# Two attention blocks, 64 pairs of graphs on one core: small transposes leave TensorE for DMAs, and every engine gets a new order of work

## The chip, the core and the metric

One core of a Trainium2 chip runs the whole kernel: TensorE (PE), VectorE (DVE), ScalarE (ACT), GpSimd (POOL) and SyncE (SP), which here issues all DMAs. The metric is the device time of one launch in microseconds (us); of several launches the median counts.

## The reference, cut to what matters

There are 128 graphs of 128 nodes with 256 features each, and one adjacency matrix per graph.

```python
h = relu(layernorm(x))                      # layer 0
q, k = split(h @ W_qk.T); v = h @ W_v.T     # 64 + 64 + 256 columns
w = sum((q @ k.T) / 8 * adj, axis=-1)       # one score per node
x = x + softmax(w, over the nodes) * v
h = relu(layernorm(x))                      # layer 1
Xw = h @ Wv + bv
sj, si = Xw @ aw[:256], Xw @ aw[256:]
alpha = adj * exp(leaky_relu(sj[None, :] + si[:, None] + ab))
T = alpha / (sum(alpha, axis=-1) + 1e-12)
H = (h @ Wk[0] + bk[0]) + (T h @ Wk[1] + bk[1]) + (T T h @ Wk[2] + bk[2])
x = x + relu(H)
```

## The kernel before, in words

Two graphs make a pair, and 64 pairs go through a software pipeline. Nodes lie on the 128 partitions. Every float32 matrix is split into a high part (type fp32r) and the rest (`_lo`), and each product is three matmuls: hi x hi, hi x lo, lo x hi.

For one pair the kernel does the following; the lines are those of the profile.

- Layer 0: statistics of `xs` on DVE (L483, L501), `rstd` and `nmr` on POOL (L289 to L318), the normalised `xn0` on ACT (L336), four transposes on PE (L601), the split into `h0_hi` (ACT, L393) and `h0_lo` (DVE, L561), the product with `w0` into bank A (PE, helpers L586 and L591), and its copy `qkvs` (ACT, L371). PE multiplies the transposed adjacency matrix by k (L702), and DVE takes its product with q, summed over columns (L512): one score per node, a column `wcol` on the partitions.
- The softmax runs over the nodes, along a row: PE turns `wcol` into a row (L731), DVE takes the maximum and its negative (L557, L573), ACT the exponentials (L365), DVE the quotient `wprob` (L473, L475). PE turns that back into a column (L609), DVE copies it to `wsm` (L416) and makes `x1s` (L424).
- Layer 1: statistics of `x1s` (L468), the same chain on POOL, `xn1` (ACT, L398), transposes (L601), `h1_hi` (L358), `h1_lo` (L454). PE multiplies by `w2`, which carries two more columns for the logits sj and si, into bank CC (258 columns); ACT saves `p2s` and `p_hi` (L381, L382), POOL makes `p_lo` (L325). PE turns sj into a row on all partitions (L721), ACT takes two exponentials per graph (L388, L389), DVE their maximum, `alpha` and the row sums (L538 to L553), ACT `tnat` (L354). PE transposes it (L662); `tt_hi` and `tt_lo` are its split.
- The two hops: bank DD holds h1 x (w0 | w1) (512 columns, L586 and L591). PE adds T x p2 to its right half (L596); that is saved as `u_hi` (ACT, L374) and `u_lo` (DVE, L488), and PE adds T x u to the left half (L596). DVE adds the bias (`hb`, L520) and makes the output (`x1s`, L568).

What orders the work: each engine runs its own list of instructions in order, and semaphores tie the lists together. `over_steps` walks steps -2 to 67, the middle ones in a hardware loop of four. In step s every engine handles several pairs: layer 0 for pair s, the softmax of s-1, layer 1's first half for s-3 and the hops of s-4. All engines use this one scheme, the first and last steps too; there a part is left out when its pair doesn't exist. SP issues three transfers of 256 KB a step: an `xs`, an `adjs`, an output.

Of the kernel before, what the change touches and what calls it, by code (L numbers as in the profile page):

```python
# [16 lines left out]
RING = 4  # L40
EPS = 1e-5
# [4 lines left out]

class Step(namedtuple("Step", "base j pairs peeled")):


    def has(self, off):  # L50
        return not self.peeled or 0 <= self.base + self.j + off < self.pairs

    def pair(self, off):
        return self.base + (self.j + off)

    def slot(self, off):
        return (self.j + off) % RING

    def done(self, off):

        return self.base + (self.j + off + 1)

    def stepped(self, back=0):

        return self.base + (self.j + 1 - FIRST - back)

    def landed(self, off):

        return self.base * (16 // RING) + 16 * ((self.j + off) // RING + 1)

    @property
    def filling(self):

        return self.peeled and self.base + self.j < RING - 1

    def at(self, number):

        return self.peeled and self.base + self.j == number


FIRST = -2


def over_steps(eng, pairs, step):

    last = pairs + 4
    lo, hi = 2 * RING, (pairs - 3) // RING * RING
    for s in range(FIRST, lo):
        step(Step(s // RING * RING, s % RING, pairs, True))
    with eng.Fori(lo // RING, hi // RING) as turn:  # L90
        for j in range(RING):
            step(Step(turn * RING, j, pairs, False))
    for s in range(hi, last):
        step(Step(s // RING * RING, s % RING, pairs, True))


def build(nc, x, adj2, wqk_t, wv_t, w1v_t, w1_bv, w1_aw, w1_ab, w1_wk, w1_bk, out):
# [16 lines left out]
    with ExitStack() as ctx:  # L114
# [6 lines left out]
        def sem(name):  # L121
# [28 lines left out]
        qkvs = sb("qkvs", [P, 2, G, QKV])  # L150


        stats = sb("stats", [P, 2, G, 6])
        carrier = sb("carrier", [P, 1])
        mv = sb("mv", [P, 2, G, 2])
        vareps, rstd = sb("vareps", [P, 2, G]), sb("rstd", [P, 2, G])
        mr, nmr = sb("mr", [P, 2, G]), sb("nmr", [P, 2, G])
        xn0, xn1 = sb("xn0", [P, G, D]), sb("xn1", [P, G, D])
        h0_hi, h0_lo = sb("h0_hi", [P, C, G, N], F32R), sb("h0_lo", [P, C, G, N], F32R)
        h1_hi, h1_lo = sb("h1_hi", [P, C, G, N], F32R), sb("h1_lo", [P, C, G, N], F32R)  # L160
        qak = sb("qak", [P, G, E])
# [25 lines left out]
        T0t = T0[:, 0:G * N].rearrange("p (g n) -> p g n", g=G)  # L187
# [4 lines left out]
        out_done = [sem(f"out_done{r}") for r in range(RING)]  # L192
        w0_in, fold_in, w01_in, w2_in = sem("w0_in"), sem("fold_in"), sem("w01_in"), sem("w2_in")
        consts, consts2 = sem("consts"), sem("consts2")
        fold_done, e_const_ready, w_hi, w_lo = sem("fold_done"), sem("e_const_ready"), sem("w_hi"), sem("w_lo")
        w2_ready, bk_sum_ready = sem("w2_ready"), sem("bk_sum_ready")
        stats0_ready, stats1_ready, xn0_ready, xn1_ready = (
            sem("stats0_ready"), sem("stats1_ready"), sem("xn0_ready"), sem("xn1_ready"))
        mv_ready, vareps_ready, rstd_ready, mr_ready, norm_ready = (
            sem("mv_ready"), sem("vareps_ready"), sem("rstd_ready"), sem("mr_ready"), sem("norm_ready"))  # L200
# [4 lines left out]
        wt_done, wmax_ready, wbias_ready, wexp_ready = (sem("wt_done"), sem("wmax_ready"), sem("wbias_ready"),  # L205
                                                        sem("wexp_ready"))
        wrec_ready, wprob_ready, wb_done, wsm_ready, x1_ready = (
            sem("wrec_ready"), sem("wprob_ready"), sem("wb_done"), sem("wsm_ready"), sem("x1_ready"))
# [14 lines left out]
        @block.sync  # L223
        def _(sp):
            def load_x(pair, slot):
                sp.dma_start(xs[:, slot], x_pairs[pair]).then_inc(x_in[slot], 16)

            def load_adj(pair, slot):
                sp.dma_start(adjs[:, slot], adj_pairs[pair]).then_inc(adj_in[slot], 16)

            load_x(0, 0)
            sp.dma_start(w0_f[:, :, 0:E2], wqk_t.rearrange("(c p) e -> p c e", p=P)).then_inc(w0_in, 16)
            sp.dma_start(w0_f[:, :, E2:QKV], wv_t.rearrange("(c p) e -> p c e", p=P)).then_inc(w0_in, 16)
            load_x(1, 1)
            sp.dma_start(wvt_f[:, :, :], w1v_t.rearrange("(c p) e -> p c e", p=P)).then_inc(fold_in, 16)
            sp.dma_start(aw_f[:, :, :], w1_aw.rearrange("(c p) t -> p c t", p=P)).then_inc(fold_in, 16)
            sp.dma_start(bv_f[:, :], w1_bv[:, :]).then_inc(fold_in, 16)
            sp.dma_start(ab_f[:, :], w1_ab.rearrange("(a o) -> a o", a=1).broadcast_to([P, 1])).then_inc(fold_in, 16)
            load_x(2, 2)
            wk_v = w1_wk.rearrange("k (c p) e -> k p c e", p=P)  # L240
            for k in range(2):
                sp.dma_start(w01_f[:, :, k * D:(k + 1) * D], wk_v[k]).then_inc(w01_in, 16)
            sp.dma_start(bk_f[:, :], w1_bk[:, :]).then_inc(fold_in, 16)
            sp.dma_start(w2_f[:, :, 0:D], wk_v[2]).then_inc(w2_in, 16)
            load_adj(0, 0)

            def step(st):
                if st.has(3) and st.has(0):
                    if st.has(-1):
                        sp.wait_ge(x1_ready, st.done(-1))  # L250
                    load_x(st.pair(3), st.slot(3))
                if st.has(1) and st.has(0):
                    if st.has(-3):
                        sp.wait_ge(alpha_ready, st.done(-3))
                    load_adj(st.pair(1), st.slot(1))
                if st.has(-4):
                    sp.wait_ge(y_ready, st.done(-4))
                    sp.dma_start(out_pairs[st.pair(-4)], x1s[:, st.slot(-4)]).then_inc(out_done[st.slot(-4)], 16)

            over_steps(sp, PAIRS, step)  # L260
            for r in range(RING):
                sp.wait_ge(out_done[r], 16 * (PAIRS // RING))

        @block.gpsimd
        def _(pool):
# [11 lines left out]
            def step(st):  # L277
                if st.at(1):

                    pool.wait_ge(w_hi, 2)  # L280
                    pool.tensor_tensor(out=w01_lo[:, :, :], in0=w01_f[:, :, :], in1=w01_hi[:, :, :].bitcast(F32),
                                       op=ALU.subtract).then_inc(w_lo, 1)
                    pool.wait_ge(w_hi, 3)
                    pool.tensor_tensor(out=w2_lo[:, :, :], in0=w2_f[:, :, :], in1=w2_hi[:, :, :].bitcast(F32),
                                       op=ALU.subtract).then_inc(w_lo, 1)
                if st.has(2) or st.has(-2):

                    pool.wait_ge(mv_ready, st.stepped())
                    pool.tensor_tensor(out=vareps[:, :, :].rearrange("p l g -> p (l g)"),  # L289
                                       in0=mv[:, :, :, 1].rearrange("p l g -> p (l g)"),  # L290
                                       in1=eps_c[:, :], op=ALU.add).then_inc(vareps_ready, 1)
                if st.has(-3):

                    if st.at(3):
                        pool.wait_ge(e_const_ready, 3)
                    pool.wait_ge(p2_saved, st.done(-3))
                    pool.tensor_tensor(out=b1[:, :], in0=p2s[:, :, SI], in1=e_const[:, :].broadcast_to([P, G]),
                                       op=ALU.add).then_inc(b1_ready, 1)
                    pool.wait_ge(b1_ready, st.done(-3))
                    pool.tensor_tensor(out=b2[:, :], in0=b1[:, :], in1=slope_c[:, :],  # L300
                                       op=ALU.mult).then_inc(bias_ready, 1)
# [19 lines left out]
                if st.has(-3):  # L321
# [450 lines left out]
```

## Time and profile before

| what | value |
|---|---|
| median of 3 runs (lowest, highest) | 657.61 us (656.88, 658.45) |
| the profiled execution: its time, its span | 658.15 us, 656.3 us |
| PE, DVE, ACT, POOL busy, share of the span | 97%, 85%, 78%, 33% |
| DMA packets' time, share of 16 engines | 25.0% |
| granted TensorE clock, mean | 0.993 of full speed |

The span runs from the first to the last instruction; the execution's own time is 1.85 us longer. Busy time of PE overlaps from one matmul to the next, so its work is read from the starts of successive matmuls, not from their durations.

### The profile page before, as it was taken

How to read it: one execution, taken by the hardware profiler on the slowest of the kernel's cores; microseconds unless marked ns; L12 is line 12 of the kernel's file. 1: busy time of each engine (PE TensorE's matmuls, PEld its weight loads, DVE VectorE, ACT ScalarE, POOL GpSimd, SP SyncE). 2: the span in 40 equal slices, each digit the busy share in tenths (PEclk: the TensorE clock that was granted, in tenths of full speed). 3: DMA queues.
4: the chain of work that ended last, by engine and by line, in shares of the span. 5: the costliest groups of instructions: out<-in, count | busy, mean ns of one | idle time of the engine just before them, and what ended most of it. 6: DMA issues, size and time to landing. Idle time of an engine off the chain costs nothing.

```text
span 656.3 us, 14737 instructions
## 1 busy us (share of the span) xinstructions
PE 638.7 (97%) x4272; PEld 590.3 (90%) x4272; DVE 554.9 (85%) x2190; ACT 509.6 (78%) x1220; POOL 214.5 (33%) x476
## 2 busy tenths in 40 slices
PE   7799999999999999999999999999999999999995
PEld 7589999999999999999999999999999999999874
DVE  3678888888888888888888888888888888888874
ACT  3587888888888878788888888887878888888762
POOL 3442333233233233233323323323323322332340
PEclk8999999999999999999999999999999999999998
DMA  6212322321222222222232232223122223222101
GB/s 184 65 49 82 96 73 74 96 80 64 96 84 70 86 96 64 80 96 71 73 96 80 64 96 82 68 90 95 64 81 96 67 77 96 79 65 81 37 29 49
DMA packets 54442, 52.03 MB, mean 79 GB/s; under 512 B 3731, under 2 KB 54422, under 8 KB 54422
## 3 DMA queue, kind: packets, MB, share of 16 engines
q1 hardware_dynamic: 54422, 51.79, 25.0%
q8 instruction: 9, 0.15, 0.1%
q14 instruction: 11, 0.09, 0.0%
HBM read 35.00 MB, written 16.78 MB: 79 GB/s over the span
## 4 chain that ended last, share of the span: by engine, by line
PE 93%; ACT 2%; DVE 1%; POOL 1%; SPq 1%; DMA 1%; issue 1%; POOLq 0%; DVEq 0%; ACTq 0%
PE DD L586 17%; PE DD L596 14%; PE A L586 14%; PE CC L586 9%; PE DD L591 9%; PE T L601 8%; PE A L591 7%; PE CC L591 5%; PE A L702 4%; PE A L721 2%; PE T L662 2%; PE CC L731 1%; PE T L609 1%; DMA bk_f<-w_bk_dram 1%; POOL rstd L309 1%
## 5 line engine op out<-in xcount | busy, mean ns | idle before, releaser
L289 POOL TENSOR_TENSOR vareps<-mv,eps_c 128x4 f32<-128x4 f32 x68 | 13.6, 200 | 318.7 <-DVE mv L501 318.7
L586 PE MATMUL DD<-w_hi,h_hi 128*128 128x512 f32 x256 | 106.8, 417 | 0.0
L325 POOL TENSOR_TENSOR p_lo<-p2s,p_hi 128x512 fp32r<-128x512 f32 x64 | 76.6, 1197 | 77.6 <-DVE alpha L545 77.6
L586 PE MATMUL DD<-w_lo,h_hi 128*128 128x512 f32 x256 | 100.9, 394 | 0.0
L586 PE MATMUL A<-w_hi,h_hi 128*128 128x384 f32 x256 | 92.7, 362 | 0.0
L371 ACT ACTIVATE qkvs<-A 128x768 f32<-128x768 f32 x64 | 52.1, 813 | 45.5 <-PE A L591 45.5
L586 PE MATMUL A<-w_lo,h_hi 128*128 128x384 f32 x256 | 86.9, 340 | 0.0
L591 PE MATMUL DD<-w_hi,h_lo 128*128 128x512 f32 x256 | 80.7, 396 | 0.0
L601 PE MATMUL T<-ident,xn 128*128 128x128 f32 x512 | 76.9, 273 | 1.2 <-ACT xn L398 1.0
L398 ACT ACTIVATE xn<-x1s,nmr,rstd 128x256 f32<-128x256 f32 x128 | 71.6, 627 | 3.3 <-POOL nmr L318 3.3
L601 PEld LDWEIGHTS T<-ident,xn 128*128 128x128 f32 x512 | 61.5, 141 | 11.6 <-issue 2.7
L591 PE MATMUL A<-w_hi,h_lo 128*128 128x384 f32 x256 | 71.1, 359 | 0.5 <-DVE h_lo L561 0.5
L309 POOL TENSOR_TENSOR rstd<-vareps,mhalf 128x4 f32<-128x4 f32 x68 | 69.1, 1017 | 0.7
L336 ACT ACTIVATE xn<-xs,nmr,rstd 128x256 f32<-128x256 f32 x128 | 69.3, 590 | 0.0
L388 ACT ACTIVATE e<-A,b 128x128 f32<-128x128 f32 x128 | 47.3, 369 | 25.5 <-PE A L721 24.7
L586 PE MATMUL CC<-w_hi,h_hi 128*128 128x258 f32 x256 | 66.9, 283 | 0.1
L586 PE MATMUL CC<-w_lo,h_hi 128*128 128x258 f32 x256 | 66.6, 281 | 0.0
L520 DVE TENSOR_TENSOR hb<-DD,bk_sum 128x256 f32<-128x256 f32 x128 | 53.9, 422 | 8.6 <-PE DD L596 2.9
L488 DVE TENSOR_TENSOR u_lo<-DD,u_hi 128x512 fp32r<-128x512 f32 x64 | 44.3, 692 | 17.6 <-ACT u_hi L374 17.6
L591 PEld LDWEIGHTS DD<-w_hi,h_lo 128*128 128x128 f32 x256 | 48.0, 188 | 11.6
L586 PEld LDWEIGHTS DD<-w_hi,h_hi 128*128 128x128 f32 x256 | 48.2, 188 | 9.8 <-DVE hb L520 0.8
L586 PEld LDWEIGHTS DD<-w_lo,h_hi 128*128 128x128 f32 x256 | 48.3, 189 | 8.6
(98 smaller groups left out, 1840.7 us busy)
## 6 DMA issues: line engine op xcount, KB each, us to landing
xs<-x_dram SPq DMA_DIRECT2D x64, 256.0 KB, 2.6
adjs<-adj_dram SPq DMA_DIRECT2D x64, 256.0 KB, 2.6
out_dram<-x1s SPq DMA_DIRECT2D x64, 256.0 KB, 2.2
w_f<-w_wk_dram SPq DMA_DIRECT2D x3, 256.0 KB, 5.3
w_f<-wv_t_dram SPq DMA_DIRECT2D x1, 256.0 KB, 4.3
wvt_f<-w1v_t_dram SPq DMA_DIRECT2D x1, 256.0 KB
w_f<-wqk_t_dram SPq DMA_DIRECT2D x1, 128.0 KB, 2.6
aw_f<-w_aw_dram SPq DMA_DIRECT2D x1, 2.0 KB
```

The lines of the kernel that those rows point to most:

```text
L309: pool.tensor_tensor(out=rstd[:, :, :].rearrange("p l g -> p (l g)"), in0=vareps[:, :, :].rearrange("p l g -> p (l g)"), in1=mhalf[:, :], ...
L325: pool.tensor_tensor(out=p2_lo[:, :, :], in0=p2s[:, :, 0:D], in1=p2_hi[:, :, :].bitcast(F32), op=ALU.subtract).then_inc(p2_lo_ready, 1)
L336: last = act.activation(xn0[:, g], xs[:, st.slot(1), g], ACT.Identity, bias=nmr[:, 0, g:g + 1], scale=rstd[:, 0, g:g + 1])
L371: act.activation(qkvs[:, st.j % 2], A[:, :, 0:QKV], ACT.Copy).then_inc(qkv_saved, 1)
L388: act.activation(e1[:, g], A[:, g, 0:N], ACT.Exp, bias=b1[:, g:g + 1])
L398: last = act.activation(xn1[:, g], x1s[:, st.slot(-2), g], ACT.Identity, bias=nmr[:, 1, g:g + 1], scale=rstd[:, 1, g:g + 1])
L488: dve.tensor_tensor(out=u_lo[:, :, :], in0=DD[:, :, D:2 * D], in1=u_hi[:, :, :].bitcast(F32), op=ALU.subtract).then_inc(u_lo_ready, 1)
L520: dve.tensor_tensor(out=hb[:, g], in0=DD[:, g, 0:D], in1=bk_sum[:, :], op=ALU.add).then_inc(hb_ready[g], 1)
L586: nc.tensor.matmul(out_, h_hi[:, c, g], w[:, c], start=(c == 0 and n == 0), stop=False)
L591: last = nc.tensor.matmul(out_, h_lo[:, c, g], w_hi_[:, c], start=False, stop=stop and c == C - 1)
L596: return nc.tensor.matmul(out_, t[:, g], v[:, g], start=False, stop=stop, **group)
L601: last = nc.tensor.transpose(out_[:, c, g], src[:, g, c * P:(c + 1) * P], ident[:, :])
```

## The change

The row of scores, the column of the softmax and the row of logits are no longer made by PE for most pairs. SP issues six small DMAs per pair instead: two turn `wcol` into `wrow` (one per graph), two turn `wprob` into `wsm`, one writes the column sj to a DRAM scratch (`sj_dram`), one reads it back as a row onto all partitions (`sj`). PE still does the first two for pairs 0 to 3, 62 and 63, and the logits for pairs 62 and 63. DVE no longer copies `wsm`, and takes the negative maximum in one instruction, with the scale of the scores folded in earlier.

The pipeline gets longer: the hops of a pair end in step p+5. For that many buffers become deeper (`qkvs` and `h1` four, `p2s`, `wcol`, the statistics two), and the output has a buffer of its own, `ys`. The statistics of the two layers become separate chains on DVE and POOL. Each engine has three lists now: `fill` for the first pairs, `step`, which the loop repeats from pair 5, and `drain` for the last.

```diff
+SOFTMAX_ON_PE = (0, 1, 2, 3, 62, 63)
+LOGITS_ON_PE = (62, 63)
 @block.sync
+def scores_to_rows(p):
+    sp.wait_ge(w_ready, p.done())
+    for g in range(G):
+        sp.dma_start(wrow[g:g + 1, p.slot(2)], wcol[:, p.slot(2), g:g + 1]).then_inc(rows_in, 16)
+def softmax_to_columns(p):
+    sp.wait_ge(wprob_ready, p.done())
+    for g in range(G):
+        sp.dma_start(wsm[:, p.slot(2), g:g + 1], wprob[g:g + 1, p.slot(2)]).then_inc(cols_in, 16)
+def logits_out(p):
+    sp.wait_ge(p2_saved, p.done())
+    sp.dma_start(sj_dram[p.slot(2)].rearrange("g n -> n g"), p2s[:, p.slot(2), :, SJ], ...
+def logits_in(p):
+    sp.wait_ge(sj_out, p.turned(LOGITS_ON_PE, 16))
+    sp.dma_start(sj[:, p.slot(2)],
+                 sj_dram[p.slot(2)].rearrange("(o g) n -> o g n", o=1).broadcast_to([P, G, N])
+                 ).then_inc(sj_in, 16)
+def store_y(p):
+    sp.wait_ge(y_ready, p.done())
+    sp.dma_start(out_pairs[p.index], ys[:, p.slot()]).then_inc(out_done[p.slot()], 16)
 @block.gpsimd
+def step(p):
+    logit_bias(p.at(-3)); split_p2(p.at(-4)); normalise0(p.at(2)); normalise1(p.at(-1))
 @block.scalar
+def step(p):
+    split_u(p.at(-5)); softmax_exp(p.at(-1)); norm_x1(p.at(-2)); transition(p.at(-4))
+    split_h1(p.at(-2)); save_qkv(p); split_p2(p.at(-3)); split_h0(p.at(1))
+    split_transition(p.at(-4)); exps(p.at(-3)); save_p2(p.at(-2)); norm_x(p.at(2))
 @block.vector
+def step(p):
+    score_bias(p.at(-1)); row_norm(p.at(-4)); split_u(p.at(-5)); softmax(p.at(-1))
+    statistics0(p.at(2)); add_bias(p.at(-5), 0); add_bias(p.at(-5), 1); make_y(p.at(-5))
+    split_h1(p.at(-2)); moments0(p.at(2)); scores(p); make_x1(p.at(-1))
+    split_transition(p.at(-4)); statistics1(p.at(-1)); edge_max(p.at(-3)); moments1(p.at(-1))
+    split_h0(p.at(1)); edge_weights(p.at(-3))
 @block.tensor
-nc.tensor.transpose(T1[:, 0:N], wprob[:, :], ident[:, :]).then_inc(wb_done, 1)
-last = nc.tensor.transpose(A[:, g, 0:N], p2s[:, g, SJ:SJ + 1].broadcast_to([P, P]), ident[:, :])
-nc.tensor.transpose(CC[:, 1, 0:N], wcol[:, :], ident[:, :]).then_inc(wt_done, 1)
+def fill(p):
+    transpose_xn0(p[0]); fold_logit_weights(); qkv_hi(p[0], 0); qkv_lo(p[0], 0); qkv_second(p[0])
...
+def step(p):
+    qkv_hi(p, 0); qkv_lo(p, 0); qkv_second(p); first_hop(p.at(-5), 0); first_hop(p.at(-5), 1)
+    transpose_xn1(p.at(-2)); transpose_xn0(p.at(1)); first_weights(p.at(-4), 0); adjacency_k(p)
+    transpose_transition(p.at(-4)); third_weight(p.at(-2)); first_weights(p.at(-4), 1)
+    second_hop(p.at(-4))
+def drain(p):
...
+    second_hop(p[4]); logits_to_rows(p[6]); first_hop(p[4], 0); transpose_xn1(p[7])
...
+    first_weights(p[6], 0); first_weights(p[6], 1); second_hop(p[6]); first_hop(p[6], 0)
+    transpose_transition(p[7]); first_hop(p[6], 1); first_weights(p[7], 0); first_weights(p[7], 1)
+    second_hop(p[7]); first_hop(p[7], 0); first_hop(p[7], 1)
```

In the diff calls that stand on lines of their own are joined with semicolons, and the indices of waits on buffers two pairs back are left out.

PE, in the hardware loop of the kernel before, from the product with the adjacency matrix to the first matmul of `w0|w1`:

```order
L702 MATMUL A<-qkvs,adjs 128x64 x2
L609 MATMUL T<-ident,wprob 128x128
L596 MATMUL DD<-u_hi,tt_hi 128x256
L596 MATMUL DD<-u_hi,tt_lo 128x256
L596 MATMUL DD<-u_lo,tt_hi 128x256
L596 MATMUL DD<-u_hi,tt_hi 128x256
L596 MATMUL DD<-u_hi,tt_lo 128x256
L596 MATMUL DD<-u_lo,tt_hi 128x256
L721 MATMUL A<-ident,p2s 128x128 x2
L613 REGISTER_ALU
L601 MATMUL T<-ident,xn 128x128 x4
L731 MATMUL CC<-ident,wcol 128x128
```

PE, in the loop of the changed kernel, from the first hop (T x u) to the product with the adjacency matrix and the transposes of `tnat`:

```order
L1058 MATMUL DD<-u_lo,tt_hi 128x256
L1063 MATMUL T<-ident,xn 128x128 x4
L1067 REGISTER_ALU
L1063 MATMUL T<-ident,xn 128x128 x4
L1050 MATMUL DD<-w_hi,h_hi 128x512
L1050 MATMUL DD<-w_lo,h_hi 128x512
L1050 MATMUL DD<-w_hi,h_hi 128x512
L1050 MATMUL DD<-w_lo,h_hi 128x512
L1054 MATMUL DD<-w_hi,h_lo 128x512 x2
L1103 MATMUL A<-qkvs,adjs 128x64 x2
L1158 MATMUL T<-ident,tnat 128x128 x2
L1050 MATMUL CC<-w_hi,h_hi 128x258
```

The transposes of `wprob`, `p2s` and `wcol` are gone from the loop, the two groups of four transposes of `xn` stand side by side, and one graph's `w0|w1` product lies between them and the adjacency product.

SP, one step in the loop of the changed kernel:

```order
L263 DMA adjs<-adj_dram 128x2x256
L281 DMA wsm<-wprob 128x1x1 x2
L293 REGISTER_ALU
L294 DMA sj<-sj_dram 128x256
L300 ISA
L300 DMA out_dram<-ys 128x2x256
L270 REGISTER_ALU
L272 DMA wrow<-wcol 1x128x1 x2
L258 ISA
L258 DMA xs<-x_dram 128x2x256
L288 REGISTER_ALU
L289 DMA sj_dram<-p2s 128x2x1
```

Three issues a step have become nine, in one order, and each waits for its own data while those behind it stand.

DVE, part of one step in the loop of the changed kernel, from the scores to the next step's maximum:

```order
L803 SCALAR_TENSOR_TENSOR qak,wcol<-A,qkvs 128x64 x2
L842 SCALAR_TENSOR_TENSOR x1s<-qkvs,wsm,xs 128x256 x2
L786 TENSOR_TENSOR tt_lo<-T,tt_hi 128x256
L751 BN_STATS stats<-x1s 128x6 x2
L869 TENSOR_TENSOR emax<-e 128x256
L767 MEMSET carrier 128x1
L769 BN_AGGR mv<-stats 128x2 x2
L775 SCALAR_TENSOR_TENSOR h_lo<-T,h_hi 128x512
L878 SCALAR_TENSOR_TENSOR alpha,rsum<-emax,adjs 128x128 x2
L816 REGISTER_ALU
L818 TENSOR_REDUCE wbias<-wrow 2x1
```

The maximum (`wbias`) now reads `wrow`, which a DMA fills, and it stands at the head of a step, with everything else of that step behind it.

## Rows read from the trace of the kernel before

**Rows 1.** The page: the span and its instructions.
```profile
span 656.3 us, 14737 instructions
```
**Rows 2.** Windows: busy of PE, PEld, DVE, ACT, POOL; granted clock, DMA share, GB/s.
```profile
58.73:611.62 552.89, 552.89 (x3763) 516.96 (x3762) 487.66 (x1935) 449.38 (x1085) 179.87 (x400) 1.00 0.25 80
```
**Rows 3.** Timeline of PE, one step: start, duration (us), line, output<-inputs.
```profile
304.69 0.28 PE L586 MATMUL CC<-w_hi,h_hi 128*128 128x258 f32 x1
...
306.13 0.55 PE L702 MATMUL A<-qkvs,adjs 128*128 128x64 f32 x4
306.52 0.28 PE L609 MATMUL T<-ident,wprob 128*128 128x128 f32 x1
...
307.35 0.38 PE L721 MATMUL A<-ident,p2s 128*128 128x128 f32 x2
...
308.35 0.39 PE L586 MATMUL DD<-w_lo,h_hi 128*128 128x512 f32 x1
...
310.92 0.60 PE L601 MATMUL T<-ident,xn 128*128 128x128 f32 x4
```
**Rows 4.** Chain of waits, the first 60 us: start, duration, what.
```profile
6.27 4.48 DMA bk_f<-w_bk_dram
...
12.97 1.58 PE A L586 x4
...
18.39 0.39 DVE qak L512 x4
...
27.47 0.21 POOL vareps L289
...
29.42 1.10 ACT xn L398 x2
...
30.66 0.63 PE T L601 x4
```
**Rows 5.** Timeline: the first transposes of PE.
```profile
7.92 0.66 PE L601 MATMUL T<-ident,xn 128*128 128x128 f32 x4 [0.18 <-ACT xn L336]
```
**Rows 6.** Chain of waits, from 600 us on.
```profile
621.21 0.45 PE T L601 x4
...
649.52 0.61 ACT u_hi L374
...
650.90 1.57 PE DD L596 x6
```
**Rows 7.** DMA issues of the whole span: KB each, us from issue to landing.
```profile
xs<-x_dram SPq DMA_DIRECT2D x64, 256.0 KB, 2.6
...
out_dram<-x1s SPq DMA_DIRECT2D x64, 256.0 KB, 2.2
```
**Rows 8.** DMA issues between 2 and 13 us.
```profile
xs<-x_dram SPq DMA_DIRECT2D x3, 256.0 KB, 5.1
```
**Rows 9.** Timeline of SP, one issue.
```profile
308.64 0.37 SPq L226 DMA_DIRECT2D xs<-x_dram  x1
```
**Rows 10.** Groups by line, 100 to 600 us: count, busy (us), mean (ns) of one.
```profile
L424 DVE SCALAR_TENSOR_TENSOR x1s<-qkvs,wsm,xs 128x256 f32<-128x256 f32 x104 | 45.4, 478 | 0.0
...
L468 DVE BATCH_NORM_STATS2 stats<-x1s 128x6 f32<-128x256 f32 x104 | 38.6, 413 | 0.0
...
L538 DVE TENSOR_TENSOR emax<-e 128x256 f32<-128x256 f32 x51 | 21.7, 426 | 11.6 <-ACT e L389 11.6
...
L365 ACT ACTIVATE wexp<-CC,wbias 2x128 f32<-2x128 f32 x51 | 17.5, 343 | 0.0
...
L557 DVE TENSOR_REDUCE wmax<-CC 2x1 f32<-2x128 f32 x51 | 13.1, 257 | 0.0
```
**Rows 11.** Timeline of DVE: the output near the end of the run.
```profile
638.15 1.57 DVE L568 SCALAR_TENSOR_TENSOR x1s<-hb,x1s 128x512 f32<-128x512 f32 x1
```
**Rows 12.** Timeline of POOL at the same time: `p_lo`.
```profile
637.97 1.20 POOL L325 TENSOR_TENSOR p_lo<-p2s,p_hi 128x512 fp32r<-128x512 f32 x1 [0.73 <-DVE alpha L545]
```
**Rows 13.** Timeline of DVE: the output in the middle of the run.
```profile
340.38 0.79 DVE L568 SCALAR_TENSOR_TENSOR x1s<-hb,x1s 128x512 f32<-128x512 f32 x1
```

More of the change, by code:

```diff
@@ L81, with at, exists, number @@
-FIRST = -2
-def over_steps(eng, pairs, step):
-    last = pairs + 4
+SOFTMAX_ON_PE = (0, 1, 2, 3, 62, 63)
+LOGITS_ON_PE = (62, 63)
+class Pair(namedtuple("Pair", "base j pairs peeled")):
+    def at(self, off):
+        return Pair(self.base, self.j + off, self.pairs, self.peeled)
+    def exists(self, off=0):
+        return not self.peeled or 0 <= self.base + self.j + off < self.pairs
+    def number(self, *numbers):
+        return self.peeled and self.base + self.j in numbers
+    @property
+    def index(self):
+        return self.base + self.j
+    def slot(self, ring=RING):
+        return self.j % ring
+    def done(self, off=0):
+        return self.base + (self.j + off + 1)
+    def landed(self):
+        return self.base * (16 // RING) + 16 * (self.j // RING + 1)
+    def turned(self, on_pe, each):
+        if self.peeled:
+            return each * len([q for q in range(self.index + 1) if q not in on_pe])
+        return self.base * each + each * (self.j + 1 - len([q for q in on_pe if q < 2 * RING]))
+    def nth(self, on_pe):
+        return on_pe.index(self.index) + 1
@@ L241, in _ @@
[L241 to L258, printed above, removed]
@@ L261, in _ @@
+            over_pairs(sp, PAIRS, fill, step, drain)
             for r in range(RING):
@@ L330, in _, with split_w0, split_w2 @@
+            over_pairs(pool, PAIRS, fill, step, drain)
         @block.scalar
         def _(act):
[L332 to L334 removed]
+            def split_w0():
+                act.wait_ge(w0_in, 32)
+                act.activation(w0_hi[:, :, :], w0_f[:, :, :], ACT.Copy).then_inc(w0_hi_ready, 1)
+            def split_w2():
+                act.wait_ge(w2_in, 16)
+                act.activation(w2_hi[:, :, 0:D], w2_f[:, :, 0:D], ACT.Copy).then_inc(w2_hi_ready, 1)
@@ L402, in _, with norm_x1, split_h0 @@
-            over_steps(act, PAIRS, step)
+            def norm_x1(p):
+                act.wait_ge(norm1_ready, p.done())
+                if p.exists(-1):
+                    act.wait_ge(tr1_done, p.done(-1))
+                for g in range(G):
+                    last = act.activation(xn1[:, g], x1s[:, p.slot(), g], ACT.Identity,
+                                          bias=nmr1[:, p.slot(2), g:g + 1], scale=rstd1[:, p.slot(2), g:g + 1])
+                last.then_inc(xn1_ready, 1)
+            def split_h0(p):
+                act.wait_ge(tr0_done, p.done())
+                if p.exists(-1):
+                    act.wait_ge(qkv_done, p.done(-1))
+                act.activation(h0_hi[:, :, :, :], T0h, ACT.Relu).then_inc(h0_hi_ready, 1)
@@ new lines, in softmax_exp, with transition @@
+            def softmax_exp(p):
+                act.wait_ge(wbias_ready, p.done())
+                if p.exists(-1):
+                    act.wait_ge(wprob_ready, p.done(-1))
+                rows = rows_bank(p)[0] if p.number(*SOFTMAX_ON_PE) else wrow[:, p.slot(2)]
+                act.activation(wexp[:, :], rows, ACT.Exp, bias=wbias[:, :], scale=1.0,
+                               accum_out=wden[:, :]).then_inc(wexp_ready, 1)
+            def transition(p):
+                act.wait_ge(rinv_ready, p.done())
+                if p.exists(-1):
+                    act.wait_ge(tt_done, p.done(-1))
+                for g in range(G):
+                    last = act.activation(tnat[:, g], alpha[:, g], ACT.Copy, scale=rinv[:, g:g + 1])
+                last.then_inc(t_ready, 1)
@@ L404, in _ @@
+            over_pairs(act, PAIRS, fill, step, drain)
         @block.vector
@@ new lines, in step @@
+            def step(p):
+                score_bias(p.at(-1))
+                row_norm(p.at(-4))
+                split_u(p.at(-5))
+                softmax(p.at(-1))
+                statistics0(p.at(2))
+                add_bias(p.at(-5), 0)
+                add_bias(p.at(-5), 1)
+                make_y(p.at(-5))
+                split_h1(p.at(-2))
+                moments0(p.at(2))
+                scores(p)
+                make_x1(p.at(-1))
+                split_transition(p.at(-4))
+                statistics1(p.at(-1))
+                edge_max(p.at(-3))
+                moments1(p.at(-1))
+                split_h0(p.at(1))
+                edge_weights(p.at(-3))
@@ L580, in _ @@
+            over_pairs(dve, PAIRS, fill, step, drain)
         @block.tensor
@@ new lines, in qkv_second, with adjacency_k @@
+            def qkv_second(p):
+                qkv_hi(p, 1)
+                qkv_lo(p, 1).then_inc(qkv_done, 1)
+            def adjacency_k(p):
+                pe.wait_ge(adj_in[p.slot()], p.landed())
+                pe.wait_ge(qkv_saved, p.done())
+                for g in range(G):
+                    last = nc.tensor.matmul(A[:, g, AK:AK + E], adjs[:, p.slot(), g, 0:N],
+                                            qkvs[:, p.slot(), g, E:E2], start=True, stop=True)
+                last.then_inc(adjk_done, 1)
@@ new lines, in logits_to_rows @@
+            def logits_to_rows(p):
+                pe.wait_ge(p2_saved, p.done())
+                if p.number(PAIRS - 2):
+                    pe.wait_ge(h0_lo_ready, PAIRS)
+                    pe.wait_ge(x1_ready, p.done())
+                else:
+                    pe.wait_ge(exps_ready, p.done(-1))
+                for g in range(G):
+                    last = nc.tensor.transpose(logit_rows(p, g), p2s[:, p.slot(2), g, SJ:SJ + 1].broadcast_to([P, P]),
+                                               ident[:, :])
+                last.then_inc(sjt_done, 1)
@@ L746 @@
+            over_pairs(pe, PAIRS, fill, step, drain)
 def kernel(x, adj, L0_gnn_W_qk, L0_gnn_W_v, L1_gnn_Wv, L1_gnn_bv, L1_gnn_aw, L1_gnn_ab, L1_gnn_Wk, L1_gnn_bk):
```

1294 lines of the change are left out of this document (882 added, 412 removed).

## Prediction

> **What bounds the kernel now.** I read the page first, then windows over the stages, then PE's timeline of one step, the chain of waits at both ends, and last the DMA issues and the other engines' durations. The span is 656.3 us [rows 1]. In the middle PE never stops: from 58.73 to 611.62 us it is busy for all of 552.89 us at the full clock, while DVE has 88% and ACT 81% [rows 2]. That stretch is 57 steps, so a step is 552.89 / 57 = 9.70 us, all of it matmuls back to back. What PE no longer does in a step is time gained, until another engine or a transfer is late.
>
> PE's work by the starts of successive matmuls [rows 3]: from 308.35 to 310.92 lie 11 matmuls of 512 columns, 0.234 each, so `w0|w1` is 12 x 0.234 = 2.80. From 307.35 to 308.35 lie seven transposes (two of `p2s`, four of `xn`, one of `wcol`) and one such matmul: (1.00 - 0.234) / 7 = 0.11 a transpose. From 306.52 to 307.35 lie the `wprob` transpose and the first hop: 0.83 - 0.11 = 0.72 a hop. The `w2` product takes 306.13 - 304.69 = 1.44, the adjacency product 0.39. Fourteen transposes are 1.54, and the rest, 9.70 - 1.54 - 2.80 - 1.44 - 1.44 - 0.39 = 2.09, is the layer-0 product.
>
> With 64 pairs PE has 64 x 9.70 = 620.8 us of work. The other 35.5 us lie at the ends. From 621.21 on, where only layer 1 of the last pairs is left, PE has three times xn1 transposes, `w2`, logits and `w0|w1` (0.44 + 1.44 + 0.22 + 2.80 = 4.90) and four times the transition's transposes and two hops (0.22 + 1.44 = 1.66), with one last `wprob` 21.4 us. It ends at 650.90 + 1.57 = 652.5 [rows 6], 31.3 later, so 9.9 are lost in the drain. The tail from there to the end is 3.8, and the fill has lost 35.5 - 9.9 - 3.8 = 21.8.
>
> **The change, part by part.** *The transposes.* Four go from a step: 4 x 0.11 = 0.44, so a step of PE alone becomes 9.26. Over 64 pairs that is 28.2; the six pairs whose softmax stays on PE keep 0.22 each and the two whose logits stay keep 0.22, 1.8 together. Net -26.4, with PE's work then 594.4. Whether all of it arrives depends on two loops between engines, and on DVE.
>
> *DVE.* It has 0.88 x 9.70 = 8.56 of busy time a step [rows 2], loses one copy and one small multiplication, and gains a memset. At 9.26 that is 92% at most, so it isn't the bound by its sum, but has only 0.7 us to spare for waits.
>
> *The scores' row.* In PE's new order the xn1 transposes start 2.09 + 0.72 = 2.81 into a step, and the adjacency product ends at 2.81 + 0.88 + 1.40 + 0.39 = 5.48. From there the scores go out, and the maximum made of them stands at the head of DVE's next step; ACT's exponential stands ahead of `norm_x1`, on which the next xn1 transposes wait. There are 9.26 + 2.81 - 5.48 = 6.59 us for that way. It takes scores 0.39 [rows 4], SP's first issue 0.37 [rows 9], the second's landing L, maximum 0.26 and exponential 0.34 [rows 10], `xn1` until PE starts 30.66 - 29.42 = 1.24 [rows 4], and some 0.5 for five hand-overs (estimate): 3.1 + L. PE therefore doesn't feel it until L is over 3.5. The trace has no landing of so small a transfer. From below I take the 2.2 us of an output, from above the 5.1 of a load whose rings are full in the first microseconds [rows 7, 8]. I take 2.6, a load in the steady state: it is the nearest row in kind, with the queue as quiet as here, and its 256 KB carry more descriptors for each engine than a column of 128 numbers. So 0.9 to spare. Queued behind the maximum are DVE's whole step, and ACT's exponential and normalisation; PE's first hop and transposes wait for these.
>
> The Trainium skill (DMA: Bandwidth & Descriptors, "Rules for kernel authors") speaks against the change: a strided last dim becomes one descriptor per element, and a transpose should not be made by a plain DMA with a rearranged access pattern, for which it gives a factor of 19. No row here shows such a transfer, and what matters here is not bandwidth but one latency; if the rule reached so far, it would be the third rival below.
>
> *The other transfers.* The softmax column has from DVE's quotient early in a step to `make_x1` behind the scores; the logits go out at a step's end and come back in the next, ahead of the exponentials, with SP's waits between. Nine issues are 9 x 0.37 = 3.3 us of 9.26. I cost these at nothing; the cover is the rest of the step, and with L at 5.1 it is gone for the softmax column too.
>
> *The second normalisation.* Behind the scores DVE does `make_x1` (2 x 0.48), `tt_lo` (as `emax`, the same size, 0.43), the statistics (2 x 0.41) and `emax` (0.43) [rows 10], and the moments, some 0.2: with the scores 3.2. POOL's chain and ACT until PE starts took 30.66 - 27.47 = 3.19 [rows 4]. With hand-overs that is 6.5 to 6.6 of the same 6.59: the tightest place in the step. Consecutive instructions overlap a little at their ends, so the true sum is lower. I take 0.02 us of waits a step, 1 us in all.
>
> *Port of DVE and POOL.* Near the end the output on DVE takes 1.57 when it starts beside `p_lo` on POOL, 0.79 when it mostly misses it [rows 11 to 13]: 0.78 for a collision. In the new order `p_lo` follows POOL's second normalisation, beside the statistics and the bias, just ahead of the output `make_y`. I cost it at nothing, up to 0.78 a step if it slips. The Trainium skill (SBUF — State Buffer, "Who interferes with whom") says that a DVE instruction with two SBUF inputs waits for a GpSimd instruction that reads SBUF, whichever came first holding the port; the rows agree with it, and by it the new neighbours of `p_lo` (one SBUF input each) should not wait, which is the cost of nothing.
>
> *Fill.* PE's first product waited for the last of the folding constants until 10.75 and began at 12.97 [rows 4], though its first transposes started at 7.92 [rows 5]. Now SP issues that load ahead of the big weights, and PE folds only the logit weights before it: start near 9.6, so 3.4 less. Products and `w2` of the early pairs are interleaved instead of standing in fixed steps; I give that 1.6 more. Fill 21.8 - 5.0 = 16.8; bounds 0 and 8 of gain.
>
> *Drain.* The last pairs are laced into each other. What the list can't cover is the wait from a second hop to the first, 650.90 - 649.52 = 1.38 [rows 6]: it stands bare for pairs 60, 62 and 63, 4.1, and I add 1.1 for the rest. Drain 5.2 instead of 9.9; bounds 0 and 7 of gain. The tail stays at 3.8.
>
> Sum: 594.4 + 16.8 + 5.2 + 3.8 + 1.0 = 621.2 of span. The profiled execution takes 658.15, 1.85 more than its span, and the median is 0.54 below it: 621.2 + 1.85 - 0.54 = 622.5. I say 622.
>
> **The rivals.** *1. Only the transposes count:* fill and drain lose as much as before, since the longer pipeline has more pairs to lead in and out. For it: the early pairs are bound by chains of waits, not by PE [rows 4]. Against it: the start 3.4 us earlier. 622 + 5.0 + 4.7 = 632.
>
> *2. The step becomes bound by DVE, POOL and ACT:* the tight second normalisation, or a collision of 0.78, makes it 9.4 to 9.9. For it: no slack in that way, and DVE at 92%. Against it: POOL's chain meets mostly DVE work with one SBUF input. At +0.35 over 57 steps 622 + 20 = 642; at +0.6 it is 656.
>
> *3. Slower: the small transfers land late.* If L is over 3.5, each step grows by L - 3.5, and PE waits ahead of its xn1 transposes. It is slower than before from (657.6 - 622) / 57 = 0.62 a step, that is from L = 4.1. At 5.1 a step is 10.9 and the run 622 + 57 x 1.6 = 713. For it: three small transfers stand in one queue with 256 KB loads, 128 descriptors each, none ever timed here. Against it: 2.2 and 2.6 us for far more bytes [rows 7].
>
> **How the numbers follow.** The forecast (616 to 628) has 0.54, rival 1 (628 to 635) 0.13, rival 2 (635 to 655) 0.16, rival 3 0.13, and 0.04 that fill and drain gain still more (below 616). The range 612 to 645 holds all but most of rival 3, the upper part of rival 2 and a little of the last: about 0.8. A change within 0.2% (1.3 us, what a measurement of this kernel can't tell from none) would need rival 2 or 3 to hit 657.6 by chance: 0.01. Faster 0.86, slower 0.13.
>
> **What would show it.** In the profile after: a period of 9.26 to 9.3 us between the transposes of successive steps; PE without idle time in the loop; the small transfers landing under 3 us after issue; DVE idle ahead of the scores, waiting for PE's adjacency product, and not ahead of `wbias`; the first layer-0 product near 9.6; PE idle only three times between the hops of the last pairs. I am wrong if PE waits ahead of the xn1 transposes for `xn1` in each step (the second loop, if POOL's chain ended last; the first, if the row of scores did), or if DVE is idle ahead of `wbias` for a DMA.

## The result, and the profile after

The changed kernel takes 1121.63 us (median of 4 runs, 1117.19 to 1126.88), the kernel before beside it 657.28 (656.88 to 658.45). The ratio is 1.704 (95% interval 1.699 to 1.709): far slower, where 622 was forecast.

The page, its span, busy time, clock slices, and the landings of the DMAs (the counterpart of [rows 1] and [rows 7]; for `adjs`, `wsm` and `sj_dram` the page gives no landing):

```profile
span 1125.1 us, 16189 instructions
...
PE 756.9 (67%) x4032; PEld 690.3 (61%) x4032; DVE 522.6 (46%) x2120; ACT 515.0 (46%) x1221; POOL 265.8 (24%) x718
...
PEclk9877868778778778788787887887877878878788
...
out_dram<-ys SPq DMA_DIRECT2D x64, 256.0 KB, 4.6
sj<-sj_dram SPq DMA_DIRECT2D x62, 128.0 KB, 4.5
wrow<-wcol SPq DMA_DIRECT2D x116, 0.5 KB, 2.0
```

No engine is near its limit now. The rows of scores land in 2.0 us, sooner than the 2.6 of the prediction. Windows, with the columns of [rows 2]: the middle, and two pieces of one step:

```profile
517.20:522.60 5.40, 0.00 (x0) 0.00 (x0) 0.00 (x0) 0.04 (x1) 0.84 (x3) 0.75 0.23 16
522.60:526.50 3.90, 3.90 (x18) 3.90 (x19) 2.74 (x14) 1.55 (x5) 0.01 (x1) 0.50 0.45 90
100.00:1000.00 900.00, 608.82 (x3245) 557.38 (x3244) 420.72 (x1724) 416.70 (x993) 210.33 (x573) 0.80 0.27 53
```

For 5 us of a step PE, DVE and nearly everything stand; then, after it has stood, PE works at a granted clock of 0.50, that is at 1.2 GHz. The DMA engines' busy share is 0.27 [rows 2 has 0.25]: the rings are not full of bytes, yet everything waits. What for, the list of waits says (200 to 900 us, some 40 steps; total, times, longest):

```profile
PEld A L1103 <- DMA adjs<-adj_dram: 242.8, 40, 6.9
PE A L1103 <- DMA adjs<-adj_dram: 225.4, 40, 6.5
...
ACT e L597 <- DMA sj<-sj_dram: 8.0, 11, 1.4
```

PE waits 5.6 us a step for the adjacency load; ACT, the reader of the logits, hardly waits for them.

SP's own waits, same stretch:

```profile
SPq L294 <- DMA sj_dram<-p2s: 195.4, 39, 7.5
SPq L272 <- DVE qak L803: 130.6, 40, 4.2
```

And one step in SP's timeline (issues; the columns are those of [rows 9]), with PE's at the same time below it:

```profile
510.04 0.36 SPq L289 DMA_DIRECT2D sj_dram<-p2s  x1
510.51 0.41 SPq L263 DMA_DIRECT2D adjs<-adj_dram  x1
513.38 1.17 SPq L281 DMA_DIRECT2D wsm<-wprob  x2
519.52 0.34 SPq L294 DMA_DIRECT2D sj<-sj_dram  x1
...
527.39 0.36 SPq L289 DMA_DIRECT2D sj_dram<-p2s  x1
```

```profile
505.26 1.12 PE L1103 MATMUL A<-qkvs,adjs 128*128 128x64 f32 x4 [5.53 <-DMA adjs<-adj_dram]
...
516.13 0.63 PE L1054 MATMUL DD<-w_hi,h_lo 128*128 128x512 f32 x2
522.61 1.11 PE L1103 MATMUL A<-qkvs,adjs 128*128 128x64 f32 x4 [5.85 <-DMA adjs<-adj_dram]
```

Read it as a loop. At 510.04 the column of logits goes out to DRAM, 256 numbers of 4 bytes, 1 KB. SP is let go by its landing only at 519.52, 9.5 us later. The adjacency load issued 0.5 us behind it reaches PE at 522.61, 12.1 us after its issue. From there PE's adjacency product and `w2`, at half clock, and ACT's copy take until the next write at 527.39: 12.57 + 4.78 = 17.35 us, the whole step, where [rows 3] had 9.70. So the reading is: the write is slow, and the load behind it in the queue is late with it. The experiments test it.

### The profile page after: what moved, and what is told of

Read it like the earlier page. It is cut to its first block and busy times, and to the rows that moved or that the text cites. A ratio compares the mean times of both kernels' runs of the same rounds, so it can differ in the third digit from the quotient of the medians.

```text
span 1125.1 us, 16189 instructions
## 1 busy us (share of the span) xinstructions
PE 756.9 (67%) x4032; PEld 690.3 (61%) x4032; DVE 522.6 (46%) x2120; ACT 515.0 (46%) x1221; POOL 265.8 (24%) x718
## 5 line engine op out<-in xcount | busy, mean ns | idle before, releaser
L1103 PE MATMUL A<-qkvs,adjs 128*128 128x64 f32 x256 | 68.4, 420 | 319.4 <-DMA adjs<-adj_dram 318.4
L1103 PEld LDWEIGHTS A<-qkvs,adjs 128*128 128x128 f32 x256 | 57.5, 312 | 344.9 <-DMA adjs<-adj_dram 343.1
L803 DVE SCALAR_TENSOR_TENSOR qak<-A,qkvs 128x64 f32<-128x64 f32 x128 | 23.9, 222 | 396.8 <-PE A L1103 396.8
L562 ACT ACTIVATE tt_hi<-T 128x256 fp32r<-128x256 f32 x64 | 24.5, 383 | 399.2 <-PE T L1158 397.3
L394 POOL TENSOR_TENSOR var<-mv,eps_c 128x2 f32<-128x2 f32 x64 | 12.5, 195 | 496.4 <-DVE mv L769 496.4
L1050 PE MATMUL CC<-w_hi,h_hi 128*128 128x258 f32 x256 | 112.4, 441 | 0.9 <-DVE h_lo L781 0.9
L1050 PE MATMUL CC<-w_lo,h_hi 128*128 128x258 f32 x256 | 103.1, 404 | 0.0
L1050 PEld LDWEIGHTS CC<-w_hi,h_hi 128*128 128x128 f32 x256 | 82.3, 321 | 1.3 <-issue 1.2
L1050 PEld LDWEIGHTS CC<-w_lo,h_hi 128*128 128x128 f32 x256 | 82.0, 320 | 0.0
L1054 PE MATMUL CC<-w_hi,h_lo 128*128 128x258 f32 x256 | 76.2, 396 | 0.0
L376 POOL TENSOR_TENSOR var<-mv,eps_c 128x2 f32<-128x2 f32 x64 | 13.2, 207 | 263.1 <-DVE mv L760 263.1
```

What stands on the lines that cost most here:

```text
L376: pool.tensor_tensor(out=var0[:, r], in0=mv0[:, r, :, 1], in1=eps_c[:, 0:G], op=ALU.add).then_inc(var0_ready, 1)
L394: pool.tensor_tensor(out=var1[:, r], in0=mv1[:, r, :, 1], in1=eps_c[:, 0:G], op=ALU.add).then_inc(var1_ready, 1)
L562: act.activation(tt_hi[:, :, :], T1t, ACT.Copy).then_inc(tt_hi_ready, 1)
L803: last = dve.scalar_tensor_tensor(out=qak[:, g], in0=A[:, g, AK:AK + E], scalar=SCORE, in1=qkvs[:, p.slot(), g, 0:E], op0=ALU.mult, op1=AL ...
L1050: nc.tensor.matmul(out_, h_hi[:, c, g], w[:, c], start=(c == 0 and n == 0), stop=False)
L1054: last = nc.tensor.matmul(out_, h_lo[:, c, g], w_hi_[:, c], start=False, stop=stop and c == C - 1)
```

## The experiments

Theory A was that the write of the column into DRAM is slow by itself and blocks the queue behind it, and that the rest of the change does what was forecast. Rivals were SP's wait for the landing, small element-wise DMAs in general, and the new orders.

**The logits back on PE.** Only the logits' DMAs are undone, with two matmuls a pair more on PE; scores and softmax still go by DMA.

```diff
-logits_in(p.at(-3))
...
-logits_out(p.at(-2))
...
-third_weight(p.at(-2))
+third_weight(p.at(-2), p.at(-3))
```

`third_weight` now turns the logits of the pair p-3 between its two graphs.

> The changed kernel with only the logits turned back to PE for all 64 pairs (two transposes a pair, 0.22 us); scores and softmax still go by four small DMAs a pair, and the orders stay but for the place of those transposes. Theory A (the element-wise write of the logits into DRAM, 256 pieces of 4 bytes, takes some 9 us on the rings, and the adjacency load behind it lands 12 us after its issue): the step falls from 17.35 to 9.5 to 9.7 us, the run to 635 to 650 us. Rival B (any of the small element-wise transfers clogs the queue, or SP's waits in order do): four of the six remain, the run stays over 800. Rival C (the new orders themselves can't go as fast): 9.9 us a step or more, 660 or more.

Measured: 644.73 us (644.41 to 644.97), ratio 0.981 (0.979 to 0.983). So what makes the run slower than before lies in the logits' DMAs; for the four small transfers left, PE, DVE and ACT don't wait between 100 and 550 us. Landings there: 2.0 us for `wrow` and `wsm`, 2.7 for `adjs`.

**The logits over a row in SBUF.** The column first becomes a row on one partition by two element-wise transfers; that row is written to DRAM in one piece and read back to all partitions.

```diff
-sp.dma_start(sj_dram[p.slot(2)].rearrange("g n -> n g"), p2s[:, p.slot(2), :, SJ], ...)
+for g in range(G):
+    sp.dma_start(sjrow[0:1, p.slot(2), g], p2s[:, p.slot(2), g, SJ:SJ + 1])
+...
+sp.dma_start(sj_dram[p.slot(2)].rearrange("(o g) n -> o g n", o=1), sjrow[0:1, p.slot(2)])
```

> The changed kernel, its logits still by DMA, but in three moves: the column goes to a row in SBUF by two element-wise transfers of 128 numbers (as the scores do), the row goes to the DRAM scratch in one contiguous transfer, and is read back to all partitions as before. Two more issues a step on SP, no element-wise write into DRAM. Theory A (only the 4-byte writes into DRAM are slow): step 9.3 to 9.8 us, run 622 to 655. Rival B (small element-wise transfers clog whatever their target): six such transfers a step and a longer chain, 1000 or more.

Measured: 660.71 us (658.33 to 662.66), ratio 1.004 (1.002 to 1.006), over the 622 to 655 of theory A. The same numbers, in two transfers of 128, land in SBUF in 2.0 us. The row now comes late by way of one transfer more: ACT waits for it 0.85 us a step (100 to 550 us):

```profile
ACT e L610 <- DMA sj<-sj_dram: 40.1, 47, 1.8
```

A step takes (537.8 - 101.1) / 45 = 9.70 us, as before the change. A collision of DVE and POOL (below) is in this run too, and no run parts the two.

**The write by itself, and its spacing.** Into the kernel before, a write of 256 constants per pair, each pair to its own place, ahead of the adjacency load, for which nobody waits. Then the numbers further apart, or half of them.

```diff
+scratch = nc.dram_tensor("scratch", [PAIRS, G, N], F32, kind="Internal").ap()
...
+sp.dma_start(scratch[st.pair(-3)].rearrange("g n -> n g"), ccol[:, :], ...)
 load_adj(st.pair(1), st.slot(1))
```

This is the one with 4 bytes between them. The others have a scratch of `[PAIRS, N, G, d]` with d of 128, 16, 4 and 2 and write to its first elements, 4 d bytes apart; the half writes `ccol[:, 0:1]` into `[PAIRS, N]`.

> The kernel before, and ahead of each adjacency load one more transfer that nobody waits for: a constant column pair (128 x 2 numbers) written element by element into the DRAM scratch, each pair at its own 1 KB. Theory A: the adjacency load lands about 12 us after its issue instead of 2.6, PE waits some 5 us a step, the run is 900 to 1000. Rival D (the write is only slow to answer, and the harm in the changed kernel came from SP standing in its wait): adjacency load at 3 to 4 us, run 657 to 665.

> As the one before, but each number goes to a DRAM place 512 bytes from the next. If the writes are slow because 128 of them fall into the same 512 bytes and are done one after another, this is fast: adjacency load at 3 to 4 us, run 657 to 670. If each small write into DRAM costs by itself, it is as slow as the dense one: 900 to 1000.

> The kernel before with the same write of 256 numbers per pair that nobody waits for, each number now 64 bytes from the next (it was 4 in the slow one and 512 in the quick one). Theory A (numbers that share 512 bytes of DRAM hinder each other): eight share 512 bytes, so the write is still slow: adjacency loads behind it land in 4 to 10 us, the run takes 680 to 1080 us. Rival C (only numbers that share the same 64 bytes hinder each other): it is as quick as at 512 bytes: landing under 3.2 us, run 655 to 662 us.

> The kernel before with half of the dense write: 128 numbers per pair instead of 256, 4 bytes apart, into 512 bytes of its own for each pair. Theory A (the numbers are written one after the other, each for about 9.5 us / 256 = 37 ns, for all queues together): the write takes about 4.7 us, adjacency loads land about 5 to 6 us after issue, which is about 2.5 to 3 later than before; the step grows by that or less, and the run takes 660 to 850 us. Rival D (the cost is per transfer and not per number, a fixed turn-around of such a write): loads land in about 10 us, the run takes about 1080 us.

> The kernel before with the write of 256 numbers per pair that nobody waits for, 16 bytes apart: four of them share each 64 bytes. At 4 bytes apart (16 share) an adjacency load behind it landed in 10.5 us, with half as many numbers in half the space in 9.7, at 64 bytes in 3.2. Theory E (numbers in the same 64 bytes are written one after the other, different 64 bytes beside each other; so (10.5 - 3.2) / 15 = 0.49 us for each further number in them): landing 3.2 + 3 x 0.49 = 4.7 us, run 657 to 720. Rival F (all or nothing: any sharing of 64 bytes costs the whole): landing 9 to 10.5 us, run over 1000 us.

> The same with the numbers 8 bytes apart: eight share each 64 bytes. Theory E: landing 3.2 + 7 x 0.49 = 6.6 us, run 700 to 900. Rival F: landing 9 to 10.5 us, run over 1000 us.

| numbers, distance | how many in 64 bytes | the write lands | `adjs` behind it | run (one each) |
|---|---|---|---|---|
| 256, 512 bytes | 1 | 1.9 | 2.9 | 658.73 |
| 256, 64 bytes | 1 | 2.1 | 3.2 | 656.97 |
| 256, 16 bytes | 4 | 2.9 | 4.1 | 658.75 |
| 256, 8 bytes | 8 | 4.2 | 6.2 | 752.39 |
| 128, 4 bytes | 16 | not shown | 9.7 | 1031.4 |
| 256, 4 bytes | 16 | not shown | 10.5 | 1080.36 |

Lines for 256 numbers from the pages' lists of landings and the list of waits (100 to 550 us): 4 bytes apart, then 64:

```profile
adjs<-adj_dram SPq DMA_DIRECT2D x64, 256.0 KB, 10.5
```

```profile
PE A L709 <- DMA adjs<-adj_dram: 127.5, 27, 5.5
```

```profile
adjs<-adj_dram SPq DMA_DIRECT2D x64, 256.0 KB, 3.2
...
scratch<-ccol SPq DMA_DIRECT2D x60, 1.0 KB, 2.1
```

Three things follow. Nobody needs to wait for the write: alone it makes 1080 of the 1122 us, so SP's wait is not the cause (the forecast for it, 900 to 1000, was too low). It is neither the number of writes nor their 4 bytes: 256 of them 64 bytes apart are quick. Half of them, as dense, are nearly as slow as all (9.7 against 10.5), which I had not expected: theory A's 37 ns a number, 660 to 850 us, failed there. The theory that numbers in the same 512 bytes hinder each other (680 to 1080 us at 64 bytes apart) failed too: there eight share 512 bytes. What counts is how many fall into one small stretch of DRAM. If that stretch is 64 bytes, each further number in it adds (4.1 - 3.2) / 3 = 0.30 to (10.5 - 3.2) / 15 = 0.49 us, and different stretches go on side by side. That is theory E, whose forecasts of 4.7 and 6.6 came near the 4.1 and 6.2 measured. The runs don't tell 64 bytes from another small length, nor what the chip does in that time. Nor did any run issue the load from another engine's queue, so whether only what stands behind the write in the same queue is late isn't shown.

**The row read out of SBUF to all partitions.** As the version over a row, but the row is read 128 times from its one partition, without DRAM.

```diff
...
+row = sjrow[0:1, p.slot(2)].rearrange("o g n -> o (g n)")
+sp.dma_start(sj[:, p.slot(2)].rearrange("p g n -> p (g n)"), row.unsqueeze(1).broadcast_to([1, P, G * N]))
```

> The changed kernel with its row of logits made inside SBUF: two transfers turn the column into a row on one partition (as the scores already go), and one transfer reads that row 128 times over and writes it to all partitions. DRAM isn't touched, and the write and the read of the scratch are gone. Theory A (only the crowded 4-byte write into DRAM was slow; all the rest of the change does what the prediction said): adjacency loads land in 2.6 to 3, the row in 2 to 4 us after its issue, ACT no longer waits for it as it did with the way over DRAM (40.1 us of waits in 450), and the run takes 622 to 645 us, a step of 9.3 to 9.6. Theory B (element-wise or repeated transfers inside SBUF cost as much as the write to DRAM, here because one partition is read 128 times): the row lands in over 6 us, the loads behind it too, and the run is over 680 us.

Measured: 852.73 us (850.22 to 855.15), ratio 1.296 (1.291 to 1.301). Theory A failed and theory B held, but for the adjacency loads, which land in 2.8: 128 KB out of one partition land in 6.6 us (out of DRAM 3.2 in the version over a row), `out_dram` behind them in 6.2, and ACT waits for the row 3.3 us a step (100 to 550 us).

```profile
out_dram<-ys SPq DMA_DIRECT2D x64, 256.0 KB, 6.2
sj<-sjrow SPq DMA_DIRECT2D x62, 128.0 KB, 6.6
```

```profile
ACT e L599 <- DMA sj<-sjrow: 117.0, 35, 4.2
```

**The row sooner.** Over SBUF and DRAM again, with one issue for the column (the two graphs' numbers interleaved; not in the diff below), ACT's copy of `p2s` ahead of the exponentials, and two of DVE's pieces ahead of their maximum.

```diff
-exps(p.at(-3)); save_p2(p.at(-2))
+save_p2(p.at(-2)); exps(p.at(-3))
-edge_max(p.at(-3)); moments1(p.at(-1)); split_h0(p.at(1))
+moments1(p.at(-1)); split_h0(p.at(1)); edge_max(p.at(-3))
```

> The row of logits goes column, row in SBUF, DRAM, all partitions, as in the version that took 660.71 us and in which ACT waited 0.85 us a step for the row (40.1 us over 47 steps). Here that way begins earlier and ends later: ACT saves p2s ahead of the exponentials of the pair before, the column goes out in one issue instead of two (both graphs laced in one row), and DVE does the moments and the split of h0 ahead of the maximum of the exponentials. Theory A (without the crowded write into DRAM the change saves four transposes a step, as the prediction said, and only the late row had cost it): waits of ACT for the row under 10 us in 100 to 550, PE idle under 10 us there, a step of 9.3 to 9.55, the run 625 to 645 us. Theory B (with no transposes on PE some other engine's loop of waits sets the step at about 9.7, whatever the row does): the run takes 650 us or more.

Measured: 699.58 us (696.95 to 700.59), ratio 1.062 (1.059 to 1.066); a step of (533.5 - 102.7) / 41 = 10.51 us by the adjacency products. ACT's wait for the row is gone, as theory A had it, but the step is neither its 9.3 to 9.55 nor theory B's 9.7, and the timeline shows a thing of another kind. DVE (first fence) and POOL (second) at 402:

```profile
402.17 1.15 DVE L898 TENSOR_SCALAR rsum<-rsum 128x2 f32<-128x2 f32 x1
...
403.44 0.67 DVE L804 TENSOR_TENSOR u_lo<-DD,u_hi 128x512 fp32r<-128x512 f32 x1
```

```profile
402.11 1.20 POOL L439 TENSOR_TENSOR p_lo<-p2s,p_hi 128x512 fp32r<-128x512 f32 x1
```

A sum over two columns takes 1.15 us, as long as `p_lo` beside it; `u_lo` comes 1.0 later and PE waits 0.88 for it. In the versions with the logits on PE and over a row, the same `p_lo` had hit `wprob`.

**`p_lo` later.** One wait in POOL's step, in the version just told and in the one with the logits on PE:

```diff
+pool.wait_ge(wprob_ready, p.at(-1).done())
 split_p2(p.at(-4))
```

> The version with the row sooner, 699.58 us, and one more wait: POOL starts p_lo only when DVE has written wprob. In that version each step's small sum on DVE (rsum + tiny, 0.146 in the others) took 1.15 us, since it started just behind p_lo on POOL (1.20); behind it stood u_lo, for which PE waited 0.88 ahead of the first hop, and the step was 10.4. Theory A (this collision is what sets the longer step): rsum back at 0.15, PE's wait of 0.9 gone, a step of 9.3 to 9.5, the run 628 to 645 us. Rival G (p_lo then collides with the output ys or another of DVE's, or the loop from PE's third weight over ACT's p2s, exponentials and norm_x sets the step anyhow): a step of 9.8 to 10.4, the run 665 to 700 us.

> The version with the logits on PE, 644.73 us, and the same wait of POOL. There p_lo collided with wprob on DVE, which took 0.94 in place of 0.27, but PE never idled in the middle. Theory A (PE's matmuls are that version's bound, and the collision is hidden): wprob back at 0.27, a step of 9.5 as before, the run 642 to 647 us. Rival H (the collision costs at the ends or by waits of PE that the windows don't show): the run is under 641 us.

Measured: 646.41 us (643.37 to 647.68), ratio 0.981 (0.978 to 0.984), and 641.98 us (640.39 to 642.10), ratio 0.975 (0.973 to 0.978). In the first, over 100 to 550 us, the sum is short again (count, shortest, median, longest in ns):

```profile
L899 DVE TENSOR_SCALAR rsum<-rsum x47: 146/147/148, 104.6 to 543.3; 128x2 f32<-128x2 f32 x47
```

Its step is (537.8 - 108.7) / 45 = 9.54 us, 0.97 less from one wait; 646.41 lies just over the 628 to 645 of theory A. The second, with the logits on PE, beats both kernels: 2.5% under before. There `wprob` is short again; before the wait of POOL, then with it:

```profile
L796 DVE TENSOR_SCALAR wprob<-wexp,wrec x47: 918/943/1087, 102.5 to 541.8; 2x128 f32<-2x128 f32 x47
```

```profile
L797 DVE TENSOR_SCALAR wprob<-wexp,wrec x48: 273/275/276, 103.7 to 549.4; 2x128 f32<-2x128 f32 x48
```

Its adjacency products, in two windows (all matmuls of a window, first and last start):

```profile
L1073 PE MATMUL A<-qkvs,adjs x16: 217/275/275, 107.2 to 135.9; 128*128 128x64 f32 x16
...
L1073 PE MATMUL A<-qkvs,adjs x16: 217/275/275, 533.9 to 562.6; 128*128 128x64 f32 x16
```

From 107.2 to 533.9 lie 45 pairs: 9.48 us a step, where it had been (535.8 - 106.0) / 45 = 9.55 before the wait. So the run lies between the two forecasts for it (642 to 647, and under 641): the collision had cost 0.07 a step there, and PE hid the rest.

## Why the prediction was wrong, step by step

**The step that failed** is "The other transfers", where the logits' way out and back was costed at nothing, under the cover of "the rest of the step". The cover fails, since it counts only who reads the logits. The write also holds the queue for 9.5 us, and the adjacency load, issued 0.5 us behind it, is due in the middle of the step: PE waits for it 5.6 us a step, and ACT for the logits next to nothing. The prediction asked "how late is the data?" and not "what stands behind it in the queue?". So neither of its signs of being wrong appeared (PE waiting ahead of the transposes of `xn1`, DVE ahead of `wbias`): PE waited ahead of the adjacency product, for a load.

Its bounds failed with it. A landing was put between 2.2 and 5.1 us, by the nearest rows in kind [rows 7, 8]. For the small transfers into SBUF the lower bound was a little high (2.0). For 4-byte writes packed into DRAM no row of before was near, and the three small transfers were taken for one kind, of 128 numbers each (the write has 256). The third rival named late small transfers, and "slower" came true, but not by its way: its condition, a landing of the scores over 3.5, never held (2.0). Its price, 713 us at a landing of 5.1, was far too low, since it counted neither the load behind nor PE at 1.2 GHz after it has stood.

The Trainium skill (DMA: Bandwidth & Descriptors, "Rules for kernel authors") was quoted with its rule on element-wise transfers and its factor of 19. Here the runs agree in part: into SBUF such a transfer landed in 2.0 us, and into DRAM with room between the numbers in 1.9 to 2.1; only packed ones were slow. The Trainium skill (DMA: Bandwidth & Descriptors, "Specifications") also says that for transfers below 512 bytes the DMA does read-modify-write. That would fit numbers in the same stretch having to follow each other, but eight of them in 512 bytes were quick (2.1 us), and the runs don't show the mechanism.

**Right:** PE's price of a transpose. With two of the four gone and no collision the step is 9.48, which is 9.70 - 2 x 0.11. **Right:** the scores' loop isn't felt (landing 2.0 against the 3.5 at which it would be), and the first layer-0 product starts at 9.90 in the changed kernel, 9.6 forecast:

```profile
9.90 0.42 PE L1050 MATMUL A<-w_hi,h_hi 128*128 128x384 f32 x1
```

**Wrong, and hidden by the big one:** the port of DVE and POOL at nothing. `p_lo` slipped beside `wprob`: 0.94 in place of 0.27 with the logits on PE, 1.16 over the row. There PE hid most: 9.55 against 9.48 a step, though windows show PE busy for 450.00 of 450.00 in both, so such a row doesn't prove that no 0.07 is lost. With the row sooner it was 0.97. The rule of the Trainium skill (SBUF — State Buffer, "Who interferes with whom") was told by half: it names `tensor_scalar` too, with a single SBUF input, among those that can enter a mode that takes both ports. `wprob` and `rsum` are that instruction, so the rule agrees with 1.15 us where 0.15 is normal; the mode itself can't be read from the trace.

**Wrong in size:** fill and drain. With the logits on PE and `p_lo` later the span is 640.2, less 64 x 9.48 it is 33.5 us at the ends; the kernel before had 35.5, the forecast 16.8 + 5.2 + 3.8 = 25.8. So 2.0 was gained, not 9.7 (these lists have the logits' turns in them). With the row sooner and `p_lo` later, the ends are 645.9 - 64 x 9.54 = 35.3, no gain. The bare waits ahead of the last first hops are there (4.2 us in four waits; 4.1 forecast for three); where the rest stayed wasn't split.

**Second rival, in part:** with all four transposes gone, `p_lo` later and the row in time, the step is 9.54 and not 9.26. The list of waits of that run (100 to 550 us) points to the first hop:

```profile
ACT p2s L593 <- PE CC L1068: 52.9, 48, 1.2
...
DVE emax L883 <- ACT e L612: 18.0, 47, 0.4
PEld DD L1072 <- DVE u_lo L805: 15.4, 47, 0.6
```

PE's load of weights waits there for DVE's `u_lo`, 0.33 each time, and with the logits on PE (`p_lo` later) it doesn't. DVE waits 0.38 a step for ACT's exponentials, and ACT 1.10 for PE's `w2`. That these three waits form one loop, and that it holds the 0.28, is argued, not tested. So 622 was out of reach of the versions tried: the best is 642.

## What to carry to other kernels

Ask of each small DMA not only when its data is due, but what stands behind it in the same queue and when that is due. Don't write single numbers side by side into DRAM: turn a column in SBUF and write the row, or leave the turn to an engine; and don't price one kind of transfer by the row of another. Where engines share a port, place the long instruction of one by the short ones of the other, and look in the trace for a short instruction that suddenly lasts as long as its neighbour.

## What the runs showed of the hardware that was not expected

- 4-byte writes into DRAM: 256 of them land in 1.9 to 2.1 us at 64 bytes or more between them, in 2.9 at 16, 4.2 at 8 and about 9.5 at 4 (one step of the changed kernel), and a 256 KB load behind them in the queue is late with them (2.9 to 10.5). The DMA engines' busy share hardly shows it (100 to 550 us: 0.32 at 4 bytes apart, 0.28 at 512).
- A transfer of 128 KB that reads one SBUF partition 128 times lands in 6.6 us, the same 128 KB out of DRAM in 3.2.
- A `tensor_scalar` over two columns lasts 1.15 us beside GpSimd's `p_lo`, 0.147 apart from it.
